# Layer norm of the finished batches inside attention, and gate and up of the second block ahead of the last batch's transposes

**Trace summary.** One profiled execution on the slowest core, in us unless ns is written; L12 is line 12 of the kernel. 1 busy time (PEld: TensorE's weight loads), 2 busy tenths in 40 slices (PEclk: granted clock), 3 DMA queues, 4 the chain that ended last, 5 costly groups with the idle time before them and its releaser, 6 DMA issues. The chain is left out here.

```text
span 2645.1 us, 37763 instructions
## 1 busy us (share of the span) xinstructions
PE 2524.5 (95%) x13198; PEld 1773.0 (67%) x13198; DVE 2179.5 (82%) x2592; ACT 1233.7 (47%) x1751; POOL 1521.9 (58%) x1126
## 2 busy tenths in 40 slices
PE   8999999999999699999999999999999999978895
PEld 6666666666665488888888765656565656537684
DVE  7888989988888487777777788898898888866685
ACT  5554554554544333333333464555455545423384
POOL 5878787878887211111111187788778777750345
PEclk9999999999999799999999999999999999988897
DMA  4122212221211100000000122122222222214112
GB/s 146 45 59 52 63 44 67 52 55 44 74 41 36 65 24 24 24 24 24 24 24 18 48 76 53 46 64 55 49 66 49 54 49 50 50 50 171 46 52 89
DMA packets 115460, 141.89 MB, mean 54 GB/s; under 512 B 63744, under 2 KB 76928, under 8 KB 114304
## 3 DMA queue, kind: packets, MB, share of 16 engines
q1 hardware_dynamic: 110480, 132.95, 18.9%
q0 software_dynamic: 1536, 4.20, 0.5%
q10 hardware_dynamic: 3312, 3.02, 0.3%
HBM read 79.36 MB, written 10.22 MB: 34 GB/s over the span
## 5 line engine op out<-in xcount | busy, mean ns | idle before, releaser
L412 POOL TENSOR_TENSOR L1a_psums<-L1a_psums,L1a_probs 128x512 f32<-128x512 f32 x384 | 497.8, 1333 | 0.0
L412 POOL TENSOR_TENSOR L0a_psums<-L0a_psums,L0a_probs 128x512 f32<-128x512 f32 x384 | 497.6, 1332 | 0.0
L1114 POOL TENSOR_TENSOR L0e_w_lo<-L0e_raw,L0e_w_hi 128x768 fp32r<-128x768 f32 x34 | 63.7, 1874 | 497.2 <-ACT L0e_w_hi L1128 497.2
L608 DVE TENSOR_REDUCE L1a_row_max<-psum 128x2 f32<-128x2048 f32 x128 | 293.5, 2293 | 57.5 <-PE psum L866 56.9
L608 DVE TENSOR_REDUCE L0a_row_max<-psum 128x2 f32<-128x2048 f32 x128 | 293.5, 2293 | 57.5 <-PE psum L866 57.1
L486 ACT ACTIVATE L1a_probs<-psum 128x1024 f32<-128x1024 f32 x256 | 251.7, 1026 | 103.3 <-PE psum L889 103.2
L486 ACT ACTIVATE L0a_probs<-psum 128x1024 f32<-128x1024 f32 x256 | 251.7, 1026 | 103.3 <-PE psum L889 103.2
L1168 DVE SCALAR_TENSOR_TENSOR xres<-psum,L0e_weights_of,xres 128x256 f32<-128x256 f32 x544 | 225.7, 478 | 22.8 <-PE psum L1341 21.9
L903 PE MATMUL psum<-L1a_probs,L1a_v 128*64 128x512 f32 x1024 | 240.5, 601 | 0.0
L903 PE MATMUL psum<-L0a_probs,L0a_v 128*64 128x512 f32 x1024 | 240.5, 601 | 0.0
L1327 PE MATMUL psum<-xnT_hi,L0e_w_hi 128*128 128x512 f32 x544 | 214.1, 394 | 5.0 <-DVE L0e_hid L1176 5.0
(11 more groups left out here) (378 smaller groups left out, 6075.7 us busy)
## 6 DMA issues: line engine op xcount, KB each, us to landing
L0a_k_hs<-L0a_k_st SPq DMA_DIRECT2D x64, 256.0 KB, 3.6
L1a_k_hs<-L1a_k_st SPq DMA_DIRECT2D x64, 256.0 KB, 3.7
L0e_raw<-in_experts SPq DMA_DIRECT2D x34, 384.0 KB, 3.0
L0a_raw<-in_attention SPq DMA_DIRECT2D x33, 384.0 KB, 3.5
L1a_raw<-in_attention SPq DMA_DIRECT2D x33, 384.0 KB, 3.4
L1weights<-in_sorted SPq DMA_DIRECT2D x2, 6144.0 KB, 18.3
L0a_q_hh<-L0a_q_hh SPq DMA_DIRECT2D x64, 128.0 KB, 2.3
L1a_q_hh<-L1a_q_hh SPq DMA_DIRECT2D x64, 128.0 KB, 2.3
```

Of the source, the lines that this page charges most:

```text
L412: nc.gpsimd.tensor_tensor(psums[:, h, :], a, probs[:, h, kv, :], ALU.add).then_inc(sem["acc"], 1)
L608: nc.vector.reduce_max(row_max[:, qt, 0:33:32], psum[:, 0:4 * BANK].rearrange("p (h k) -> p h k", h=2), axis=AX.X).then_inc(sem["max"], 1)
L1114: nc.gpsimd.tensor_tensor(w_lo[:, par, :], raw[:, par, :], w_hi[:, par, :], ALU.subtract)\
```

**Timings so far.**

| | us |
|---|---|
| median of 3 runs | 2643.67 (2642.06 to 2645.89) |
| the profiled execution: time, span | 2646.74, 2645.1 |
| busy in the span: PE, DVE, POOL, ACT | 2524.5 (95%), 2179.5 (82%), 1521.9 (58%), 1233.7 (47%) |
| granted TensorE clock, mean of the span | 0.973 |
| granted clock, 880 to 893, 893 to 905, 905 to 915 us (first layer, from the output projection to the router) | 0.50, 0.50, 0.61 |
| granted clock, 2368 to 2381, 2381 to 2393, 2393 to 2404 us (second layer, the same) | 0.50, 0.50, 0.64 |

**Computes.**

```python
x = x + xattn0(layernorm(x), ctx)   # 16 heads of 64, softmax over 1024 keys, output product and bias
x = x + ffn0(layernorm(x))          # sigmoid router, 6 of 32 experts (hidden 128), 2 shared experts, all weighted and added
x = x + xattn1(layernorm(x), ctx)
x = x + ffn1(layernorm(x))          # router argmax: 1 of 8 experts (hidden 512), and a shared expert of 512
```

**Change tried.**

`norm_phase` is gone. Inside attention each batch now also normalises the batch before it, whose residual is complete, for the experts: statistics in segment 1 of a batch, scales in segments 2 to 4 together with those of the next batch, and transposes in segments 5 and 6 for the next batch and 7 and 8 for the one before. The second layer stores those rows to HBM (`normal`) and loads them back for the sort. The last batch is normalised at the expert phase's head. Attention's last segment issues the loads of the router and of the first chunk, and 40 and 12 transposes of the identity stand around its last output projection. The head of the expert phase has a new order on TensorE, its first round is written out ahead of the loop, and the clearing of semaphores and the zeroing of `sorted_x` move into it.

```diff
+                    NEXT_STATS, LAST_STATS, ROOT, INNER, OUTER, BIAS = 0, 1, 2, 3, 4, 7
+                    def batches_of(b):
+                        return [(c, n * QT) for n, c in enumerate((b + 1, b - 1)) if 0 <= c < BATCH and (n == 0 or c < BATCH - 1)]
+                    GROUPS = {}
+                    for b in range(BATCH):
+                        for place, (c, column) in enumerate(batches_of(b)):
+                            for half in range(2):
+                                GROUPS[b * HP + 5 + 2 * place + half] = (2 * c + half, column + 2 * half)
...
+                            if i + 2 == SEGMENTS:
+                                sp.wait_ge(sem["clo"], 2 * (BATCH if again else BATCH - 1))
+                                prefetch(sp)
...
+                            if i % HP == ROOT:
+                                root(i // HP)
+                                exponential_again(i // HP)
+                            if i + 1 in GROUPS:
+                                scale_rows(i + 1)
...
+                        busy(40, 3)
                         for half in range(2):
                             output(SEGMENTS - 1, half)
+                        busy(12, 3)
...
+                        if dispatch is not None:
+                            sp.dma_start(rows[:, 0:TAIL, :], normal[0:TAIL * P, :].rearrange("(t p) d -> p t d", p=P)).then_inc(sem["kept"], 16)
+                        if prefetch[0] is not None:
+                            prefetch[0](sp)
+                        if wipe is not None:
+                            sp.wait_ge(sem["zero"], 1)
+                            sp.dma_start(wipe.rearrange("(t p) d -> p t d", p=P),
+                                         zeros[:, :].unsqueeze(1).broadcast_to([P, wipe.shape[0] // P, DIM])).then_inc(sem["wiped"], 16)
+                        sp.dma_start(raw[1], packed[1, :, :]).then_inc(sem["raw1"], 16)
...
+                        copy_logits(0)
+                        for g in range(2):
+                            normalise(g)
+                        copy_logits(1)
+                        copy_logits(2)
+                        for g in range(2):
+                            high_rows(g)
                         act.wait_ge(sem["turned"], 1)
+                        unit(0, 0)
+                        unit(0, 1)
+                        copy_logits(3)
+                        act.wait_ge(sem["turned"], 2)
+                        nc.scalar.activation(scores[:, :, :], bank(7, NT * E).rearrange("p (t e) -> p t e", e=E),
                                              ACT.Sigmoid if G else ACT.Copy).then_inc(sem["scores"], 1)
-                        run(act, unit)
+                        first_round(act, unit)
+                        other_rounds(act, unit)
...
                         pe.wait_ge(sem["rlo"], 1)
+                        for blk in range(BLK - 1):
+                            route(blk)
+                        gate_up(0, 0)
+                        gate_up(0, 1)
+                        for g in range(2):
+                            transpose_rows(g)
+                        turn(range(BLK - 1))
+                        gate_up(0, 2)
+                        pe.wait_ge(sem["copied"], BLK - 1)
+                        pe.wait_ge(sem["xlo"], 2)
+                        route(BLK - 1)
+                        gate_up(0, 3)
+                        turn([BLK - 1])
+                        down(0, 0)
+                        pe.wait_ge(sem["scores"], 1)
+                        down(0, 1)
+                        unit(0, 4)
                         if dispatch is not None:
                             count()
-                        pe.wait_ge(sem["scores"], 1)
-                        run(pe, unit, 2)
+                        first_round(pe, unit, 5)
+                        other_rounds(pe, unit)
```

More of the change, by code:

```diff
@@ L66, in build @@
         xres = sb(stack, "xres", [P, NT, DIM])
+        ctx_stage = sb(stack, "ctx_stage", [P, SKV])
         ctx_scope = stack.enter_context(scope())
@@ L80, in bank @@
             return psum[:, n * BANK:n * BANK + width]
[L83 to L210, removed]
@@ L220, in attention_phase @@
+        def attention_phase(tag, weights, value_weights, bias, xres, prefetch, source=None, again=False, keep=False, clear=()):
             with scope() as s:
@@ L285, in raw_weights, with number, columns_of, counted_stats @@
                         return raw_of.get(n, raw[:, :])
-                    STATS, ROOT, INNER, OUTER, GROUPS, BIAS = 0, 1, 2, 3, (4, 5), 6
-                    def next_batch(i, step):
-                        return i // HP + 1 if i % HP == step and i // HP + 1 < BATCH else None
-                    def next_group(i):
-                        return 2 * (i // HP + 1) + GROUPS.index(i % HP) if i % HP in GROUPS and i // HP + 1 < BATCH else None
+                    NEXT_STATS, LAST_STATS, ROOT, INNER, OUTER, BIAS = 0, 1, 2, 3, 4, 7
[6 more added lines that the diff above has]
+                                GROUPS[b * HP + 5 + 2 * place + half] = (2 * c + half, column + 2 * half)
+                    ORDER = [None, None] + sorted(GROUPS)
+                    KEPT = len([i for i in GROUPS if GROUPS[i][1] >= QT])
+                    def number(i):
+                        return ORDER.index(i) if i in GROUPS else None
+                    def columns_of(b):
+                        used = [column for _, column in batches_of(b)] if b >= 0 else [0]
+                        return slice(min(used), max(used) + QT)
+                    def counted_stats(b, step):
+                        done = QT
+                        for c in range(b + 1):
+                            for n, (_, column) in enumerate(batches_of(c)):
+                                if c < b or (column == 0) or step == LAST_STATS:
+                                    done += QT
+                        return done
+                    def rows_of(c):
+                        return 2 * ORDER.index((c - 1) * HP + 6)
                     def group_columns(g):
@@ L340, in load_values, with keep_rows @@
                             sp.dma_start(raw_v[:, :], value_weights[n % (HP // 2), :, :]).then_inc(sem["rawv"], 16)
+                        def keep_rows(i):
+                            g, column = GROUPS.get(i, (0, 0))
+                            if keep and column >= QT:
+                                sp.wait_ge(sem["xn"], 2 * number(i))
+                                sp.dma_start(normal[2 * g * P:2 * (g + 1) * P, :].rearrange("(t p) d -> p t d", p=P), xn[:, :, :])\
+                                    .then_inc(sem["kept"], 16)
                         def segment(i):
+                            keep_rows(i)
                             n = prepares(i)
@@ L387, in _ @@
                             segment(i)
+                        if keep:
+                            sp.wait_ge(sem["kept"], 16 * KEPT)
                     @block.gpsimd
@@ L490, in root, with exponential_again, normalise, scale_rows @@
                         def root(b):
-                            act.wait_ge(sem["var"], b + 1)
-                            nc.scalar.activation(std[:, :], var[:, :], ACT.Sqrt).then_inc(sem["sqrt"], 1)
-                        def exponential_again():
-                            nc.scalar.activation(junk[:, :], var[:, 0:1], ACT.Exp)
-                        def normalise(to, g, t):
-                            act.wait_ge(sem["scale"], g // 2 + 1)
-                            n = 2 * (g % 2) + t
+                            act.wait_ge(sem["var"], b + 2)
+                            nc.scalar.activation(std[:, columns_of(b)], var[:, columns_of(b)], ACT.Sqrt).then_inc(sem["sqrt"], 1)
+                        def exponential_again(b):
+                            n = columns_of(b).start
+                            nc.scalar.activation(junk[:, :], var[:, n:n + 1], ACT.Exp)
+                        def normalise(to, b, g, t, n):
+                            act.wait_ge(sem["scale"], b + 2)
                             nc.scalar.activation(to, xres[:, 2 * g + t, :], ACT.Identity, bias=shift[:, n:n + 1], scale=rstd[:, n:n + 1])\
                                 .then_inc(sem["xn"], 1)
-                        def high_rows(g, place):
-                            act.wait_ge(sem["tr"], g + 1)
+                        def scale_rows(i):
+                            g, column = GROUPS[i]
+                            act.wait_ge(sem["tr"], number(i))
+                            if keep:
+                                kept = len([j for j in GROUPS if j < i and GROUPS[j][1] >= QT])
+                                if kept > 0:
+                                    act.wait_ge(sem["kept"], 16 * kept)
+                            for t in range(2):
+                                normalise(xn[:, t, :], (i - 1) // HP, g, t, column + t)
+                        def high_rows(n, g, place):
```

(124 more changed lines are left out.)

230 lines of the change are left out of this document (132 added, 98 removed).

**Forecast.** TensorE was taken to bound the kernel nearly everywhere (95% busy), but to stand in a chain of waits before the experts. Savings of 17 and 15 us less 9 us of costs gave 23 us less: 2620 us, range 2607 to 2633.

**Effect.** Run time stayed within half a per cent, down by 0.27%.

| | before | changed |
|---|---|---|
| first measurement, median (lowest to highest) | 2643.86 us (2641.67 to 2647.29, 8 runs) | 2636.44 us (2635.26 to 2639.66, 8 runs) |
| ratio, 95% interval | | 0.9973 (0.9963 to 0.9984) |
| second measurement, later | 2645.08 us (2641.65 to 2647.58, 17 runs) | 2660.05 us (2638.79 to 2676.09, 12 runs) |
| ratio, 95% interval | | 1.0057 (1.0031 to 1.0082) |
| span of the profiled execution (first measurement) | 2645.1 us | 2637.6 us |

The change saved 7.4 us in the first measurement, where 23 were forecast. Measured again, it cost 15 us, with executions that lie up to 37 us apart. Both have to be explained, the second as far as the traces reach.

A forecast was written before the change was run, and what follows sets the result against it.

The forecast's parts named there:

- TensorE stands in a chain between the output projection and the experts: Before the experts' first gate and up: TensorE waits for statistics, transposes and router weights, 34.0 us (second layer 34.1).
- 15 us saved at the second layer's head: Second layer's head: 15 us saved, with the next chunk's load queued behind the kept rows and the sorted weights.
- 17 us saved at the first layer's head, counted to the fifth unit: First layer, output's end to fifth unit's gate and up: 48.2 us before, about 31 after, so 17 saved.
- the forecast's 31 us: First layer's head after the change: 25.7 us of work at full clock plus some 5 us of ScalarE waits.
- 7 us for twelve new groups of transposes in attention, and 2 us for table loads: Attention: 12 more groups of four transposes at 0.6 us, 7 us; table loads in each layer's last batch, 2 us.
- Nothing for VectorE's small operations in attention: Attention: the forecast's sum, 17 + 15 - 9, holds no cost for VectorE's small operations.
- The strongest way to a slower kernel: VectorE lags 3 us in each of 12 attention segments, late chunk eats second layer's gain: 2653 us; chance of slower 0.03.

**Why the prediction was wrong: attention paid for a collision with GpSimd, and VectorE's routing held the first layer's head.**

Two terms of the forecast missed, and in the first measurement they weigh about the same: the first layer's head gave 7.8 us in place of 17, and attention cost 16.9 us in place of 9. With 0.8 us more than forecast from the second layer and 0.8 from the start, that is 7.5 us in the traces, not 23.

The loss in attention comes from a collision of VectorE with GpSimd. The change lengthened VectorE's step in segment 2 of every batch (segments counted from 0) from three small operations (none in the last batch) to six, at a place where GpSimd, late from splitting the next batch's context, still splits weights in seven of the eight batches. In its mild form this cost 8.8 us in the first measurement's trace: with GpSimd's work on the context moved out of the way, and nothing else, segment 2 fell from 27.8 to 26.5 us, attention by 9.0 us in both layers together, and the kernel measured 2628.1 us, against 2636.4. In its hard form one cast of VectorE waits 12.5 us and the segment takes 39 us; two traces with attention unedited and only the head reordered show this twice each, and in all four cases the cast ends 0.29 us behind the last of GpSimd's additions. The hard form is the likely cause of the second measurement, where the changed kernel took 2638.8 to 2676.1 us (ratio 1.0057, 1.0031 to 1.0082, against 0.9973, 0.9963 to 0.9984, in the first), but no trace shows a long execution of the changed kernel itself.

Step by step:

- *TensorE stands in a chain between the output projection and the experts, and the change takes that chain apart.* Right. The statistics of 16 tiles, eight groups of transposes and the router's load are gone from the head.
- *15 us saved at the second layer's head.* Right in size: the stage from attention's last segment to the end fell by 15.8 us (305.5 to 289.7), and by 13.7 to 14.3 in four other traces with the same second-layer head. In part this was luck: the number was carried over from the first layer, where it missed.
- *17 us saved at the first layer's head, counted to the fifth unit.* This step failed: 7.8 us (668.6 to 660.8). To the fifth unit it was 14.6 us (48.2 to 33.6 behind the output); the forecast's 31 us took full clock, and the traced clock was 0.72 in the router and 0.58 around the third gate and up. Above all, the sum ended too early. Behind the fifth unit VectorE bounds the stage, busy 32.8 of 34.2 us with the routing and the units, and the stage follows the end of the routing: in all eight traces the second layer's first segment begins 563.5 to 565.2 us behind that end, which itself lies 86.8 to 105.2 us behind the start of attention's last segment. The routing begins 35.5 us behind the output projection, as before (35.6): the last batch's transposes stand behind two gate and ups, the scores behind a third and a fourth, and VectorE idles 10.1 us just ahead. What the stage did gain is that some units' work on VectorE is done before the routing starts: four units' products stand between its steps and not seven, and it takes 30.9 us from start to end and not 39.1. Placing the transposes and the router's last block first brought the routing forward and took the stage from 660.8 to 652.2 us, with the same work; moving the second block's gate and up alone behind the transposes took it to 653.0. With the collision out of the way the first of these orders gave 3.7 us in the medians and 10.4 in the profiled executions; how much of it a typical execution gets stays open.
- *7 us for twelve new groups of transposes in attention, and 2 us for table loads.* Right in size: attention with the context moved costs 7.9 us over before in both layers together, and its segments with a new group take 0.5 to 0.9 us more.
- *Nothing for VectorE's small operations in attention.* The sum has no term for them, and this step failed: segment 2 alone cost 9.4 us. The table loads were not it: in the batch without a context to split, the same loads stood in segment 2 and it cost 0.26 us. One of the operations, 0.15 us by itself, took 1.47 us, ending with GpSimd's splitting of the weights at 88.3 us. The trace of the kernel before showed the warning: in segment 2 one of three such operations took 1.25 us (88.12 to 89.37), ending with the same splitting (89.35). It cost no time there, because TensorE's output projection still found its input ready.
- *The strongest way to a slower kernel: VectorE falls behind in each of the twelve segments with a second batch, 3 us in each.* VectorE it was, but not there. Those segments cost under 1 us each. The loss lay in segment 2, 1.3 us mostly and 12.7 sometimes.

How the mild form grows to 1.3 us: VectorE comes free when GpSimd's splitting ends, 2.6 us into the segment, before and after the change. Then one more small operation followed before, and five follow now, so its output chain begins 3.4 us into the segment and not 2.8; with the context moved it begins at 2.1. The chain's cast comes among GpSimd's additions and takes 1.53 us, against 0.84 before and 1.59 with the context moved, where it starts 1.3 us sooner. TensorE's output projection, which did not wait before or with the context moved, waits 0.55 and 0.45 us for VectorE. So it takes both, the collision and the longer step behind it.

The Trainium skill's page "SBUF — State Buffer", section "Who interferes with whom", says that a VectorE instruction with two SBUF inputs contends with a GpSimd instruction that reads SBUF, and one in a two-port mode, which a cast can enter, with GpSimd, for one shared pair of ports, and that the one that issues first blocks the other for the whole instruction. By that rule the addition should end with the GpSimd instruction that it met, and the trace agrees, 88.32 us (86.85 + 1.47) and 88.30. For the cast in the long segments the trace differs: the wait did not end with one GpSimd instruction of some 1.3 us, but after all that were left in the row. What decides between 1.5 and 12.5 us for the same cast, asked for at 94.53 and 94.52 us, no run here shows.

**What to carry to other kernels.**

Before moving small VectorE operations into a busy stretch, look at what GpSimd does at that moment, and in the trace of before for an operation there that already takes longer than alone: a step of six operations cost a segment 1.3 us when its first met GpSimd's weight splitting and nothing when GpSimd was done, while a step of three met it without cost. GpSimd's splitting of the context, moved to other segments, was worth 9.0 us in the trace. When a head is shortened, count to the point where the steady loop is reached, and by the engine that is busy last: in the first layer that was VectorE with its routing, not TensorE with its units. A kernel whose engines collide in this way should be timed over many executions and more than once; here eight executions said 7.4 us faster and twelve others 15 us slower.

**What the runs showed of the hardware.**

A cast of 128x512 from SBUF to SBUF takes 0.43 us with GpSimd idle, 1.26 us in the median within the changed kernel's attention, and 12.5 us in single cases: in four of the 28 segments 2, over four traces with attention unedited, in which the step met the splitting. All 28 asked 8.8 to 8.9 us into the segment. Where the cast came earlier (8.3 us or less before the change, 7.5 with the context moved), none of 32 waited so long. In a long case GpSimd's twelve additions ran closer together, 14.79 us in place of 15.60 for the same twelve, as if VectorE got none of the gaps between them. Such a case can come more than once in an execution, at different batches: twice in the first layer in one trace, once in each layer in another. While GpSimd splits the weights, a VectorE reciprocal of 128x4 with one input took 0.18 us, and the product of two 128x4 inputs beside it 1.25 us instead of 0.16.
